# Second attention of an eight-part transformer kernel: its neighbours move into its batch pipeline, and its weights are split beside the experts

**Profiler page.** One profiled execution on the slowest core, in us unless ns is written; L12 is line 12 of the kernel. 1 busy time (PEld: TensorE's weight loads), 2 busy tenths in 40 slices (PEclk: granted clock), 3 DMA queues, 4 the chain that ended last, 5 costly groups with the idle time before them and its releaser, 6 DMA issues. The chain is left out here.

```text
span 1846.9 us, 32139 instructions
## 1 busy us (share of the span) xinstructions
PE 1514.6 (82%) x11282; PEld 1324.2 (72%) x11282; DVE 853.0 (46%) x2336; ACT 540.6 (29%) x1300; POOL 362.2 (20%) x487
## 2 busy tenths in 40 slices
PE   2589986389981799898998469999999987995765
PEld 2356655379981688787887469999999986874654
DVE  4466653312225466565665531111111115875996
ACT  1133332011211454444544111111111112334553
POOL 1011100011103333232322000100000015650222
PEclk8699997589995899999999569999999998997888
DMA  4667511166313100000000144432445342100000
GB/s 104 112 95 103 76 16 46 61 225 215 102 52 102 58 7 7 8 7 2 1 2 1 46 151 160 162 115 70 159 162 190 131 123 77 52 23 1 8 16 23
DMA packets 95258, 141.86 MB, mean 77 GB/s; under 512 B 9952, under 2 KB 77920, under 8 KB 95024
## 3 DMA queue, kind: packets, MB, share of 16 engines
q1 hardware_dynamic: 78464, 110.50, 19.8%
q0 software_dynamic: 7760, 21.80, 5.7%
q10 hardware_dynamic: 8928, 8.13, 1.3%
HBM read 113.14 MB, written 14.42 MB: 69 GB/s over the span
## 5 line engine op out<-in xcount | busy, mean ns | idle before, releaser
L1347 PEld LDWEIGHTS f_ph<-f_xgT,f_w 128*128 128x128 f32 x3232 | 374.3, 194 | 23.9 <-issue 19.9
L1347 PE MATMUL f_ph<-f_xgT,f_w 128*128 128x128 f32 x3232 | 375.6, 277 | 18.7 <-DMA f_w<-in_f_w 17.3
L1357 PE MATMUL f_py<-f_w,f_hT 128*128 128x256 f32 x992 | 224.5, 379 | 0.0
L1357 PEld LDWEIGHTS f_py<-f_w,f_hT 128*128 128x128 f32 x992 | 183.5, 190 | 22.7 <-issue 0.2
L1319 POOL DMA_INDIRECT f_xg<-normed_x,order x62 | 59.0, 952 | 642.5 <-PE f_px L1336 506.1
L1421 DVE TENSOR_TENSOR f_hT<-f_ph,f_gate_o 128x512 f32<-128x512 f32 x78 | 53.9, 692 | 266.0 <-ACT f_gate_o L1383 266.0
L851 ACT ACTIVATE a_work<-a_ps,a_bias 128x128 f32<-128x128 f32 (+1 forms) x256 | 104.3, 420 | 154.8 <-DVE a_bias L931 97.2
L989 POOL TENSOR_TENSOR a_work<-a_work,a_recip 128x256 f32<-128x256 f32 (+1 forms) x128 | 103.3, 828 | 231.5 <-DVE a_recip L946 231.5
L1383 ACT ACTIVATE f_gate_o<-f_ph 128x512 f32<-128x512 f32 x78 | 46.6, 597 | 295.2 <-PE f_ph L1347 295.1
L549 DVE CUSTOM_DVE_ANT_0 a_shut_s<-a_ps,a_neg 128x256 f32<-128x256 f32 x256 | 93.3, 420 | 46.0 <-PE a_ps L328 45.6
L488 ACT ACTIVATE a_pT<-a_ps 128x1024 f32<-128x1024 f32 x64 | 65.6, 1025 | 120.3 <-PE a_ps L328 120.3
(11 more groups left out here) (324 smaller groups left out, 2907.2 us busy)
## 6 DMA issues: line engine op xcount, KB each, us to landing
f_w<-in_f_w SPq DMA_DIRECT2D x70, 1024.0 KB, 7.3
sorted_y<-f_yg ACTq DMA_DIRECT2D x62, 128.0 KB, 1.7
a_qs<-a_part SPq DMA_DIRECT2D x48, 128.0 KB, 4.6
a_ks<-a_part POOLq DMA_DIRECT2D x48, 128.0 KB, 7.4
normed_x<-xn SPq DMA_DIRECT2D x16, 256.0 KB, 2.6
x<-in_x SPq DMA_DIRECT2D x1, 2048.0 KB, 8.8
a_ctxT<-in_ctxT SPq DMA_DIRECT2D x8, 256.0 KB, 10.8
a_mask<-in_mask SPq DMA_DIRECT2D x8, 256.0 KB, 8.7
```

What stands on the lines that cost most here:

```text
L1347: mm = pe.matmul(ph[:, q, n, f * P:(f + 1) * P], w[:, s, k, (q * FQ + f) * P:(q * FQ + f + 1) * P], xgT[:, s, k, :], start=(k == 0), stop= ...
L1357: mm = pe.matmul(py[:, s, 0:D], hT[:, s, f, :], w2[:, s, f, :], start=(f == 0), stop=(f == FT - 1))
```

**Old kernel.**

| | us |
|---|---|
| median of 3 runs | 1850.4 (1850.07 to 1850.73) |
| the profiled execution's own time | 1848.76 |
| its span in the profile | 1846.9 |
| TensorE busy | 1514.6 (82%) |
| VectorE busy | 853.0 (46%) |
| ScalarE busy | 540.6 (29%) |
| GpSimd busy | 362.2 (20%) |
| mean granted TensorE clock | 0.903 |

**Task.**

```python
x = x + moe0(layernorm(x))        # one expert of eight per token: y * gate, scattered back
# second attention, 16 heads of 64, causal, keys and values from ctx_1024
xn = layernorm(x)
q, k, v = xn @ w_q.T, ctx @ w_k.T, ctx @ w_v.T          # w_*: 1024 x 256
scores = einsum('bhid,bhjd->bhij', q, k) / sqrt(64)
attn = softmax(where(causal, scores, -inf))
x = x + (attn @ v) @ w_o.T
# second expert layer: two experts of eight per token
xn = layernorm(x)
logits = xn @ gate_w.T                                   # 8 experts
```

**Change tried.**

- The stages `combine` and `layer_norm` ahead of `attention1` go. Inside it batch b+1 is gathered, added to x, normalised and turned during the units of batch b; only batch 0 comes ahead of the first unit. The root of the variance is taken by six small operations on GpSimd in place of ScalarE's square root.
- The `layer_norm` with router behind it goes too: each batch's norm, turning and logits follow some 18 to 27 steps behind its first unit, and the normalised rows are stored by batch. The last step is now 83 in place of 73.
- The four weights are loaded and split by GpSimd during the first expert layer, in GpSimd's own queue: loads of 1 MB at tiles 1, 2, 7 and 11, and half a weight's high or low part at each of the tiles 4 to 19.
- The hardware loop of `attention1` is written out.

```diff
+def split_weights(nc, ctx, io):
+    H64 = H * D1
+    names = ("wq", "wk", "wv", "wo")
+    shapes = ([P, DK, H64], [P, DK, H64], [P, DK, H64], [P, H64 // P, D])
+    high = [ctx.enter_context(nc.sbuf_tensor("a1_%s_high" % n, s, F32R)) for n, s in zip(names, shapes)]
+    low = [ctx.enter_context(nc.sbuf_tensor("a1_%s_low" % n, s, F32R)) for n, s in zip(names, shapes)]
+    raw = [ctx.enter_context(nc.sbuf_tensor("a1_raw%d" % n, [P, DK * H64], F32)) for n in range(2)]
+    FIRST = 4
+    def beside(pool, i, loaded, made):
+        def load(n):
+            if n >= 2:
+                pool.wait_ge(made, 4 * (n - 1))
+            pool.dma_start(raw[n % 2][:, :].rearrange("p (a n) -> p a n", a=shapes[n][1]),
+                           io["a1_" + names[n]].rearrange("k p n -> p k n")).then_inc(loaded, 16)
+        if i in (1, 2):
+            load(i - 1)
+        if FIRST <= i < FIRST + 16:
+            n, step = divmod(i - FIRST, 4)
+            cols = slice(step // 2 * H64, (step // 2 + 1) * H64)
+            h, l = (t[:, :, :].rearrange("p a n -> p (a n)")[:, cols] for t in (high[n], low[n]))
+            if step == 0:
+                pool.wait_ge(loaded, 16 * (n + 1))
+            if step % 2 == 0:
+                pool.tensor_copy(h, raw[n % 2][:, cols]).then_inc(made, 1)
+            else:
+                pool.wait_ge(made, 4 * n + step)
+                pool.tensor_tensor(l, raw[n % 2][:, cols], h, ALU.subtract).then_inc(made, 1)
+            if step == 3 and n < 2:
+                load(n + 2)
+    return high, low, beside
...
+def attention1(nc, top, x, xt, io, consts, weights, ys, dest, share, router):
...
+    AHEAD, BEHIND, ROUTE = U - 3, 2 * U + 7, 3 * U + 3
+    rw, logits, xs = router
...
-        def every_step(engine, step):
-            for n in range(OUT):
-                step(0, n)
-            with engine.Fori(0, B // 2 - 1) as pair:
-                for n in range(OUT, OUT + 2 * U):
-                    step(pair, n)
-            for n in range(OUT + (B - 2) * U, OUT + B * U):
-                step(0, n)
+        steps = range(B * U + ROUTE - U + 1)
+        def is_batch(b):
+            return 0 <= b < B
+        def in_front(n, place):
+            return n // U + 1 if n >= 0 and n % U == place and is_batch(n // U + 1) else None
+        def behind(n, lag):
+            return (n - lag) // U if n >= lag and (n - lag) % U == 0 and is_batch((n - lag) // U) else None
...
+            def store(b):
+                sp.wait_ge(norm3, TB * (b + 1))
+                sp.dma_start(xs.rearrange("(n p) d -> p n d", p=P)[:, b * TB:(b + 1) * TB, :], xn3[:, :, :]
+                             ).then_inc(stored, 16)
+            load(0)
+            load(1)
+            load(2)
+            for b in range(B):
+                if b + 3 < B:
+                    load(b + 3)
+                store(b)
+            sp.wait_ge(stored, 16 * B)
...
+                if in_front(u + 1, 3) is not None:
+                    pe.wait_ge(out2, in_front(u + 1, 3) + 1)
+                if behind(u + 1, ROUTE) is not None:
+                    pe.wait_ge(logits_out, behind(u + 1, ROUTE) + 1)
+                if behind(u + 1, BEHIND) is not None:
+                    pe.wait_ge(out3, behind(u + 1, BEHIND) + 1)
...
-            def step(pair, n):
-                for behind, work in ((TURN, turn), (SCORE, scores), (0, project_values), (OUT, output), (VALUE, values),
-                                     (0, project)):
-                    if is_unit(n - behind) and (work is not project_values or n % 4 == 1):
-                        work(pair, n - behind)
-            every_step(pe, step)
+            def turn_rows(b, n, xn, normed, done):
+                for t in range(TB):
+                    pe.wait_ge(normed, TB * b + t + 1)
+                    if n >= 5 and t == 0:
+                        pe.wait_ge(exp_done, upto(min(n - 3, B * U - 2), 4))
+                    for k in range(DK):
+                        mm = pe.transpose(ps[:, SB, k * S + t * P:k * S + (t + 1) * P], xn[:, t, k * P:(k + 1) * P],
+                                          consts["ident"][:, :])
+                mm.then_inc(done, 1)
+            def route(b, n):
+                pe.wait_ge(out3, b + 1)
+                pe.wait_ge(exp_done, upto(min(n - 3, B * U - 2), 4))
+                if b >= 1:
+                    pe.wait_ge(logits_out, b)
+                for t in range(TB):
+                    for k in range(DK):
+                        row = b * S + t * P
+                        mm = pe.matmul(ps[:, SB + 1, t * E:(t + 1) * E], xt[:, k, row:row + P], rw[:, k, :],
+                                       start=(k == 0), stop=(k == DK - 1))
+                mm.then_inc(routed, 1)
+            turn_rows(0, 0, xn2, norm2, turned2)
+            for n in steps:
+                if is_unit(n - TURN):
+                    turn(n - TURN)
+                if is_unit(n - SCORE):
+                    scores(n - SCORE)
+                if is_unit(n) and n % 4 == 1:
+                    project_values(n)
+                if in_front(n, 3) is not None:
+                    turn_rows(in_front(n, 3), n, xn2, norm2, turned2)
+                if behind(n, ROUTE) is not None:
+                    route(behind(n, ROUTE), n)
+                if behind(n, BEHIND) is not None:
+                    if behind(n, BEHIND) >= 1:
+                        pe.wait_ge(out3, behind(n, BEHIND))
+                    turn_rows(behind(n, BEHIND), n, xn3, norm3, turned3)
+                if is_unit(n - OUT):
+                    output(n - OUT)
+                if is_unit(n - VALUE):
+                    values(n - VALUE)
+                if is_unit(n):
+                    project(n)
...
+                act.wait_ge(out2, b + 1)
+                act.activation(src[:, s, 0, 0, :, :], xt[:, :, b * S:(b + 1) * S], ACT.Copy).then_inc(src_high, 1)
+            def rows_turned(b, ready, done):
+                act.wait_ge(ready, b + 1)
+                act.activation(xt[:, :, b * S:(b + 1) * S], ps[:, SB, :].rearrange("p (k s) -> p k s", k=DK), ACT.Copy
+                               ).then_inc(done, 1)
+            def keep_logits(b):
+                act.wait_ge(routed, b + 1)
+                act.activation(logits[:, b * TB:(b + 1) * TB, :], ps[:, SB + 1, 0:TB * E].rearrange("p (t e) -> p t e", t=TB),
+                               ACT.Copy).then_inc(logits_out, 1)
+            rows_turned(0, turned2, out2)
+            split(0)
...
+                if in_front(n, 3) is not None:
+                    rows_turned(in_front(n, 3), turned2, out2)
+                if behind(n, ROUTE) is not None:
+                    keep_logits(behind(n, ROUTE))
+                if behind(n, BEHIND) is not None:
+                    act.wait_ge(src_split, 2 * (behind(n, BEHIND) + 1))
+                    rows_turned(behind(n, BEHIND), turned3, out3)
                 if is_unit(n):
-                    parts(pair, n)
-                if n % U == 2 and is_unit(n + 6):
-                    split(pair, (n + 6) // U)
-            every_step(act, step)
+                    parts(n)
+                if in_front(n, 4) is not None:
+                    split(in_front(n, 4))
...
-            dve.wait_ge(wq_in, 16)
-            dve.tensor_copy(high[0][:, :, :], raw[0]).then_inc(wq_high, 1)
-            dve.wait_ge(wq_high, 1)
-            dve.tensor_tensor(low[0][:, :, :], raw[0], high[0][:, :, :], ALU.subtract).then_inc(wq_split, 1)
-            dve.wait_ge(wk_high, 1)
-            dve.tensor_tensor(low[1][:, :, :], raw[1], high[1][:, :, :], ALU.subtract).then_inc(wk_split, 1)
-            dve.wait_ge(wv_high, 1)
-            dve.tensor_tensor(low[2][:, :, :], raw[2], high[2][:, :, :], ALU.subtract).then_inc(wv_split, 1)
-            def out_parts(pair, u):
+            count = [0]
+            def combine(b):
+                dve.wait_ge(gathered, 16 * TB * (b + 1))
+                for t in range(TB):
+                    row = b * TB + t
+                    dve.scalar_tensor_tensor(out=x[:, row, :], in0=yt[:, t, :], scalar=share[:, row:row + 1],
+                                             in1=x[:, row, :], op0=ALU.mult, op1=ALU.add).then_inc(added, 1)
+            def statistics(b, st, mv, before, until, root_done, done):
+                dve.wait_ge(before, until)
+                for t in range(TB):
+                    dve.bn_stats(st[:, t, :], x[:, b * TB + t, :]).then_inc(parts_done, 1)
+                count[0] += TB
+                dve.wait_ge(parts_done, count[0])
+                if b >= 1:
+                    dve.wait_ge(root_done, b)
+                for t in range(TB):
+                    ins = dve.bn_aggr(mv[:, t, :], st[:, t, :])
+                ins.then_inc(done, 1)
+            def normalise(b, mv, rstd, root_done, turned, xn, done):
+                dve.wait_ge(root_done, b + 1)
+                if b >= 1:
+                    dve.wait_ge(turned, b)
+                for t in range(TB):
```

(128 more changed lines are left out.)

175 lines of the change are left out of this document (80 added, 95 removed).

**Predicted.** TensorE was taken to bound the middle of the second attention, while engines work one behind the other around it. Savings of -73 us and costs of +30 us summed to -43, so 1807 us, range 1794 to 1826.

**Effect.** Run time went down by 3.0%.

The changed kernel takes 1794.85 us in the median of 4 runs (1793.41 to 1801.08) against 1850.24 us (1847.19 to 1850.73) for the kernel before, a ratio of 0.9704 with a 95% interval of 0.9688 to 0.9721: 55 us, or 3.0%, faster. The span of its profile is 1792.5 us against 1846.9 us.

A forecast was written before the change was run, and what follows sets the result against it.

The forecast's parts named there:

- The sign: Whole kernel: the change makes it faster, chance 0.96, against 0.01 for the same and 0.03 for slower.
- the main mechanism: Around the second attention engines work one behind the other; those serial stretches shrink to one batch's work, -38 and -21 us.
- both ends of the attention: Gather to first projection falls from 51.4 to about 14 us; last residual to logits from 29.7 to about 9.
- The cost inside the units: Second attention's units: streamed work costs +13 us for turnings and small products and +10 us for delays.
- the stretch ahead: First gather of the combination to first projection: 51.4 us become about 14, with no wait for the last weights: -38.
- the end: Last residual to the logits: 29.7 us shrink to one batch's norm, turning and logits, about 9: -21.
- the hardware loop's inner boundaries: Second attention: two inner loop boundaries, costing some 7 us each, go: -14 us.
- TensorE's added work: Second attention: some 96 turnings and small products, priced at 53.0 us for 384 turnings, cost +13 us.
- stalls of in-order engines: Second attention: GpSimd's roots and gathers delay its shares and TensorE waits on turned rows, about 1.2 us a batch: +10.
- its slower rival: In-order engines stall each other, 7 us for each of 8 batches, plus 10 in the experts' start: 1873 us; slower 0.03.
- the ramp: Start of the second attention: it no longer waits for the last weights, counted within the -38 us.
- the experts' start: Start of the expert layer: 2 MB more take 7 to 9 us at 231 GB/s; splits and later loads cost little: +7.

**Why the prediction was right, and where it missed.**

The forecast was 1807 us with a range from 1794 to 1826; the median of 1794.9 us lies inside it by 1 us. The sign, the main mechanism and both ends of the attention came as forecast. The cost inside the units was put 11 us too high, and that the time still fell inside the range is in part luck.

**The main cause.** The kernel is faster by 55 us because work of all eight batches that ran one stage after another, with TensorE idle or at half clock, now runs inside the attention's units, and only one batch's share is left at each end. From the first gather of the combination to the first projection it is 14.2 us in place of 51.4, from the last residual to the logits 8.3 in place of 29.4. With combination and norm ahead put back as stages the kernel took 1819.5 us, which is 25 us slower; the stretch up to the first projection was 45.1 us, and the units gave back 5.2 us. With the norm and logits behind put back it took 1798.7 us; the stretch at the end grew by 21.4 us and the units gave back 13.5. The rest are the loop written out (13.4 us in the profile of the kernel that had only this edit, 9.8 us in its time) and the weights loaded and split beside the experts (1843.1 us with this edit alone, 7.2 us faster than before).

**Do the parts add up?** By the profiles, in us: 25.7 for streaming combination and norm ahead, 7.9 for norm and logits behind, 13.4 for the loop and for the weights 6.5 at the first projection and 3.8 in the units, less about 4 in the experts (their stage took 194.6 to 198.2 us in five kernels with the loads at the first tiles, 194.4 and 191.0 in the two without), which makes 53 of the 54.4 us of span. By the times the same four make 23.3 + 3.7 + 9.8 + 7.2 = 44 of 55 us; their intervals are 3 to 6 us wide on each side, so the times confirm that the part ahead is the largest, but neither the order of the other three nor the sum.

**What held.** The forecast put the stretch ahead at -38 and it was -37.2; it put one batch's front at 14 us and it was 14.2. It put the end at -21 and about 9 us, and it was -21.0 and 8.3. It put the hardware loop's inner boundaries at -14, and the units took 13.35 us less with the loop written out alone: the two steps in which the loop turned took 12.0 and 12.1 us and take 5.3 now. The Trainium skill, in "Runtime: NRT & Kernel Launch", section on instruction fetch mechanics, says that a taken branch to code outside the fetched pages makes the engine wait for a fetch, and that kernels are unrolled for it. The traces agree in that TensorE's idle time at the turn is released by nothing that the profile shows (2.4 and 1.8 us "issue"), and that the written-out loop has no such step; that it is a fetch that ends these waits, none of them shows.

**What missed: the cost inside the units.** The forecast added 13 us for TensorE's added work and 10 us for stalls of in-order engines, 1.2 us a batch. Of one batch in the middle the traces show, with no loop turn in it, 47.65 us in the kernel before with only its loop written out and 49.94 us in the changed kernel; TensorE is busy for 2.24 of the 2.29 us more. The stalls, then, cost next to nothing on balance, and this is the step that failed. TensorE's waits on the streamed rows are 3.0 us in all, but its waits on GpSimd's shares fell from 6.9 to 3.2 us. A possible wait was priced without counting the slack that it meets: GpSimd's root takes about 2 us, and its shares are made a whole step of 5.3 us before they are turned, which the forecast itself held against its slower rival. TensorE's added work was priced too low, as all 96 instructions were taken at the 0.14 us of a turning: between the first and the last low parts of q and k TensorE is busy for 371.1 us in place of 354.8, 16 us more (a batch has 0.76 and 0.66 us of turnings and 0.96 us of logits, overlaps counted twice). The units got 2.0 us shorter while the loop gave 13.35 us and the weights 3.8 us, so in the profile they pay about 15 us for the streamed work in place of the 23 forecast. So the two misses partly cancel.

**What missed: the ramp.** The ramp is the way from the first projection to the first low parts of q and k. In the kernel before it took 9.0 us; the other weights were being split on ScalarE and VectorE meanwhile. Now it is 3.6 us, and with the weights' part alone 3.6 us too. Part of that comes back in the next step: with the weights' part alone all units took 3.8 us less. The forecast said that the ramp no longer waits for the last weights, but its -38 held less than 1 us for it. These 4 us and the 8 us above, less 0.7 us by which the loop gave less than forecast, are the 11 us by which the units beat the forecast.

**What missed a little: the experts' start.** Forecast +7, measured +4.3 up to the combination's first gather. The mechanism was right: with the loads moved two tiles later the first product came 15.9 us after the first gather in place of 20.1. The size was priced at 231 GB/s; in 373 to 383 the DMA ran at 342 GB/s with a share of 0.98, and of the 6 us that 2 MB take at that rate 3.6 showed in the first product (20.1 against 16.5 us after the first gather). Moved two tiles later the loads cost no less: the stage took 199.6 us against 198.2, and the kernel 1798.6 us. What the loads cost the stage as a whole is not settled: with the weights' part alone it took 194.6 us, and the two kernels without the loads took 194.4 and 191.0 us.

**What stays open.** The part behind the logits took 1.5 us more in the changed kernel's profile; in the other profiles of unchanged code it moved between 801.0 and 804.2 us, so it is not put down to the change. Why the written-out loop alone gained 3 us less in time than in its steps wasn't found.

**What to carry to other kernels.**

Where stages for all batches stand on both sides of a pipeline that TensorE bounds, streaming them through it turns two serial stretches into one batch's latency each, and costs the pipeline about TensorE's own time for the moved work. Price that time from busy rows of the same shapes, and a feared stall only after asking how many steps of slack lie between the maker and the user. Here the part ahead, four turnings a batch, kept 26 of its 31 us; the part behind, which has the logits' eight products of 8 columns as well, kept 8 of 21.

**What the runs showed of the hardware.**

- TensorE's granted clock fell to 0.50 without any idle time. In the kernel that computed the logits three times over, 24 matmul instructions with 8 columns each ran for 3.3 us back to back; the clock, 1.00 before them, was 0.61 in 786 to 788, 0.50 to 792 and 1.00 again from 794. With 8 such instructions (0.96 us) it stayed at 1.00. The Trainium skill, in "TensorE: Matmul & The Clock Gate", section "What's actually happening", says that the clock is set by how busy the engine has been recently. Here the trace differs: the engine was busy for 2.00 of 2.00 us in each of these stretches while the clock fell, and the measurement decides. All that the edit added were products of 8 columns; their width and number were not varied further, and the cause stays open.
- A turn of the hardware loop over a body of 16 steps cost 6.7 to 6.9 us each time, of which TensorE was idle for about 4 us (2.4 and 1.8 us) and at a lowered clock for much of the rest (0.74 in the mean of 755 to 765), while entering and leaving the loop cost nothing that shows: those steps took 5.28 us with the loop and written out.
- Six small operations on GpSimd for a root of two columns took 2.1 us (564.0 to 566.1), 0.7 us of it the power function, against 0.2 us for each of the others.
